# The carried row of a graph network's edge pass, added by a 128x128 product with the identity

**Profile.** The page is one execution under the profiler, slowest core; times in us unless marked ns, Lnnn a source line. Parts: engine busy times, 40 slices in busy tenths (PEclk is TensorE's granted clock), DMA queues, the critical chain, the costliest instruction groups (busy, mean ns, idle before and its releaser), DMA issues.

```text
span 2133.6 us, 24888 instructions
## 1 busy us (share of the span) xinstructions
PE 1677.0 (79%) x6790; PEld 1136.7 (53%) x6791; DVE 1112.6 (52%) x3188; ACT 1042.1 (49%) x2441; POOL 524.8 (25%) x544
## 2 busy tenths in 40 slices
PE   2179999954665767585757576899989999999998
PEld 1054444423333434343434343677777777977777
DVE  6867667744766676676676775554443000211011
ACT  0045555533554556554655464554536554554443
POOL 3400000026665656565656550000000000000000
PEclk8589999975888988797989898999999999999999
DMA  5215555563443535453545434333324333363432
GB/s 152 54 44 188 198 184 192 196 200 99 122 122 101 164 96 154 113 154 105 137 117 144 130 110 157 108 125 96 122 78 126 111 118 108 108 204 125 137 114 76
DMA packets 283919, 276.81 MB, mean 130 GB/s; under 512 B 77249, under 2 KB 252182, under 8 KB 283510
## 3 DMA queue, kind: packets, MB, share of 16 engines
q1 hardware_dynamic: 238022, 173.52, 26.8%
q0 software_dynamic: 23952, 66.46, 12.1%
q10 hardware_dynamic: 21792, 35.10, 4.5%
HBM read 188.02 MB, written 86.96 MB: 129 GB/s over the span
## 4 chain that ended last, share of the span: by engine, by line
PE 59%; DVE 16%; issue 7%; another core or an unknown queue 7%; ACT 3%; DMA 1%; SPq 0%; ACTq 0%; DVEq 0%
PE PS L1472 27%; PE PS L1835 10%; PE PS L302 6%; PE PS L1897 6%; PE PS L1455 4%; PE PS L1445 4%; DVE side L290 2%; DVE side L292 2%; DVE stg L2137 1%; DVE work L2146 1%; ACT work L1701 1%; ACT a_pe L1364 1%; DVE carried L2119 1%; DVE top L2131 1%
## 5 line engine op out<-in xcount | busy, mean ns | idle before, releaser
L1640 POOL DMA_INDIRECT work<-feat_tab,fidx_i x499 | 481.7, 965 | 689.1 <-issue 500.6
L1472 PE MATMUL PS<-a_pe,y_hi 128*128 128x512 f32 (+3 forms) x1440 | 550.5, 389 | 11.8 <-ACT a_pe L1364 11.8
L1472 PE MATMUL PS<-a_pe,y_lo 128*128 128x512 f32 (+2 forms) x1392 | 518.4, 375 | 0.0
L1364 ACT ACTIVATE a_pe<-a_in 128x1536 fp32r<-128x1536 f16 (+2 forms) x240 | 319.7, 1336 | 285.7 <-PE PS L1472 274.2
L1701 ACT ACTIVATE work<-work 128x64 f32<-128x64 f32 x1344 | 334.5, 335 | 33.3 <-issue 33.1
L1897 PE MATMUL PS<-work,stg 128*128 128x260 f32 x1008 | 311.0, 462 | 1.9 <-ACT work L1701 1.8
L1472 PEld LDWEIGHTS PS<-a_pe,y_hi 128*128 128x128 f32 (+1 forms) x1440 | 271.9, 189 | 69.5 <-ACT a_pe L1364 13.5
L310 ACT ACTIVATE counts<-PS 128x512 f16<-128x512 f32 x235 | 136.3, 595 | 316.9 <-PE PS L302 148.8
L1472 PEld LDWEIGHTS PS<-a_pe,y_lo 128*128 128x128 f32 x1392 | 263.0, 189 | 50.4 <-issue 5.7
L292 DVE TENSOR_SCALAR side<-iota_c,pairs_in 128x512 f16<-128x512 f16 x705 | 246.4, 349 | 0.0
L1897 PEld LDWEIGHTS PS<-work,stg 128*128 128x128 f32 x1008 | 218.6, 228 | 47.1 <-issue 6.0
(11 more groups left out here) (267 smaller groups left out, 1660.3 us busy)
## 6 DMA issues: line engine op xcount, KB each, us to landing
a_in<-a_tab SPq DMA_DIRECT2D x162, 384.0 KB, 3.2
feat_tab<-stg ACTq DMA_DIRECT2D x120, 260.0 KB, 2.1
a_tab<-counts SPq DMA_DIRECT2D x235, 128.0 KB
work<-feat_tab,fidx_i POOLq DMA_INDIRECT x499
a_in<-a_tab SPq DMA_DIRECT2D x27, 288.0 KB, 2.9
a_in<-a_tab SPq DMA_DIRECT2D x27, 220.5 KB, 2.8
h_tab<-outs SPq DMA_DIRECT2D x42, 130.0 KB
a_in<-a_tab SPq DMA_DIRECT2D x18, 256.0 KB
```

Source lines behind the costliest of these rows:

```text
L1364: act.activation(a_pe[:, load % A_PE, 0:whole, 0:n], a_in[:, load % A_IN, 0:whole, 0:n], ACT.Copy).then_inc(s_conv, 1)
L1472: mm = pe.matmul(SUMS(ug, n)[:, f, :], y[0:rows_of, kb, f * P:(f + 1) * P], a_pe[0:rows_of, load % A_PE, kb % KB, 0:n], start=(kb == 0 and ...
L1640: pool.indirect_dma_start(out=ring[:, s, 0:FE], out_offset=None, in_=feat_tab[:, :], in_offset=bass.IndirectOffsetOnAxis(ap=idx, axis=0)). ...
```

**Old kernel.**

| what | us |
|---|---|
| median of 3 runs | 1977.29 (1975.55 to 1984.16) |
| span of the profiled execution | 2133.6 |
| edge pass in the profiled execution, about | 515 to 1303 |
| busy in 700 to 900 us: TensorE, VectorE, ScalarE, GpSimd | 131.65, 142.84, 111.55, 117.85 |
| TensorE's granted clock, 700 to 900 us | 0.85 |
| TensorE's granted clock, 1400 to 2133 us | 0.99 |

**Reference program.**

```python
h = jnp.maximum(_layernorm(x, axis=-1), 0.0)
# attention layer, R = 8 relations, H = 4 heads of 64
feat_all = jnp.einsum('ni,rhid->rnhd', h, conv_weights)
feat_src_e = feat_all[edge_type, edge_src]
feat_dst_e = feat_all[edge_type, edge_dst]
el = jnp.sum(feat_src_e * attn_l[edge_type], axis=-1)
er = jnp.sum(feat_dst_e * attn_r[edge_type], axis=-1)
e = jax.nn.leaky_relu(el + er, negative_slope=0.2)
m = jax.ops.segment_max(e, edge_dst, num_segments=3750)
ex = jnp.exp(e - m[edge_dst])
denom = jax.ops.segment_sum(ex, edge_dst, num_segments=3750)
alpha = ex / denom[edge_dst]
x = x + (segment_sum(alpha[..., None] * feat_src_e, edge_dst).reshape(3750, 256) + h_bias)
# then layer norm, relu, and three layers with mean aggregation over the same edges:
agg = jax.ops.segment_sum(h[src], dst, num_segments=n) / deg
h = jax.nn.relu(agg @ W_agg[l] + h @ W_self[l] + b_hid[l])
```

**Patch.** The tile `carried` becomes a 128-row square, zeroed once ahead of the pass, of which VectorE goes on writing row 0. Line 1920 multiplies it by the 128x128 identity and adds the product to all 128 rows of the bank, where it used to multiply a 1x1 one by the 1-row tile and add to row 0 alone. The engines' common start waits for one buffer more.

```diff
-        carried = sb("carried", [1, RW])
+        carried_sq = sb("carried_sq", [P, RW])
+        carried = carried_sq[0:1, :]
...
             @block.scalar
             def _(act):
-                act.wait_ge(s_in, 8)
+                act.wait_ge(s_in, 9)
...
             @block.tensor
             def _(pe):
-                pe.wait_ge(s_in, 8)
+                pe.wait_ge(s_in, 9)
...
                     quarter_sum(i, j, 2)
                     pe.wait_ge(s_rs, num(i, j, 2, 2))
                     settle(pe, i)
-                    pe.matmul(PS[0:1, out_bank(i, j), 0:EXT], ones[0:1, 0:1], carried[:, 0:EXT], start=False, stop=True,
+                    pe.matmul(PS[:, out_bank(i, j), 0:EXT], ident[:, :], carried_sq[:, 0:EXT], start=False, stop=True,
                               skip_group_check=True).then_inc(s_grp, 1)
...
                 dve.memset(fac[:, :], 1.0).then_inc(s_in, 1)
-                dve.wait_ge(s_in, 7)
+                dve.memset(carried_sq[:, :], 0.0).then_inc(s_in, 1)
+                dve.wait_ge(s_in, 8)
...
             @block.sync
             def _(sp):
-                sp.wait_ge(s_in, 8)
+                sp.wait_ge(s_in, 9)
```

**Outcome.** The edit hardly moved the run time (-0.38%).

The changed kernel takes 1968.16 us in the median (18 runs, 1960.85 to 1975.91), the kernel before 1975.56 us in the same comparison (18 runs, 1968.28 to 1984.16). The ratio is 0.9962 with a 95% interval of 0.9948 to 0.9976: 7.5 us or 0.38% faster, 4.7 to 10.3 us by the interval.

What follows compares the result with a forecast made beforehand. TensorE was not taken as the edge pass's limit: scores wait for gathered rows, with an unknown queue the chain's largest part. Saving 1.3 us, less zeroing of at most about 0.67 us, gave about -1 us: 1977.3 to 1976 us, range 1963 to 1984.

Steps and rivals of the forecast that it cites:

- the size of the term: At the end of each edge-pass step, the new pair of passes saves about 0.03 us, 1.3 us over 42 steps.
- that idle time would take up most of it: In the edge pass, TensorE's 155.6 us idle before the score transposes takes up most of a 1.3 us saving or 5.9 us loss.
- The rival, a higher clock: In the edge pass, full-array passes keep the clock up: summing passes save 18 us, to 1959 us; over 0.5% faster: 0.26.

**Why the forecast was right about the time and wrong about two of its steps.**

The forecast was 1976 us, no difference of over 0.5%, with a range of 1963 to 1984 us. The kernel came out at 1968.16 us, 0.38% faster. Range and class held, but the forecast saving was 1 us and the measured one 7.5 us. That the class held is in part luck: a saving seven times the forecast's stayed just under 0.5%, and the interval of the ratio reaches 0.52%.

**The main cause.** A 1x1 product between 128x128 products stops TensorE from loading weights ahead, on both sides of it. In a trace of the kernel before, the weight-load unit stood idle for 0.34 us before the one-by-one weights and for 0.44 us before those of the window behind them; with the 128x128 identity the weights load 0.22 us ahead of their pass and no load shows an idle mark. From the start of a step's last quarter of sums to the window behind the carried row it took 2.478 us before and 2.296 us after, in 33 and 38 of the 40 steps that have such a window; the others ran at the lower clock. 0.182 us times 42 is 7.6 us, and 7.5 us (4.7 to 10.3) were measured. With the 128x128 product kept and a 1x1 product of 4 zero columns put behind it, the kernel took 1977.65 us, ratio to before 1.0000 (0.9982 to 1.0018), and the gain was gone.

That 7.6 and 7.5 us agree so closely is partly luck. The chain of waits has the old pair in only 19 of the 42 steps, and in the two traces compared the 40 stretches together fell from 110.3 to 95.0 us, of which 0.182 us a step makes 7.3; the rest is fewer steps at the lower clock, two in place of seven.

**First missed step: the size of the term.** The forecast took 0.53 us for the old product's pair of passes and 0.50 us for the new one's, a saving of 0.03 us a step. The new pair takes 0.44 us. The 0.50 came from dividing eight passes' span of 2.02 us by eight; but that span ends with the modelled end of the last pass, 0.38 us long, while the passes start about 0.23 us apart, since each overlaps the one before. That is 0.09 us a step. The other 0.09 us lay ahead of the old pair: it began 1.951 us behind the start of the quarter, the new pair 1.858 us. The forecast looked at the pair alone, from its first start to its successor's, and the delay before the first start was charged to the quarter. Reading the weight loads beside the passes would have shown it.

**Second missed step: that idle time would take up most of it.** The forecast read 155.6 us of idle TensorE before the next scores as room, from a trace in which the edge pass was held up. In an undisturbed trace of the kernel before TensorE still waits 99.5 us for scores (505 to 1125 us). After the change it waits 105.8 us, so a part of what it saved did turn into waiting, but the greater part of a change at this place reaches the end. A second identity product, of zeros, lengthens the step's end by 0.44 us, 18.4 us over the pass, and made the kernel 13.8 us slower by the ratios, whatever part of that came by the clock. Two loops close through TensorE ahead of that idle time. VectorE can build the next windows only when TensorE has used the last ones, and only behind them does it come to the next scores: its wait for TensorE to use the windows fell from 11.5 to 2.9 us. GpSimd can gather into a buffer only when its quarter has been summed: its wait for that fell from 15.0 us (18 times) to 4.2 us (4 times), and the 499 gathers ran from the first to the last in 640.8 us in place of 646.8 us. These are single traces, but both waits are longer in all the slower kernels than in the changed one (table below). Idle time in front of an engine is room only if nobody whose work ends that idle time waits for it.

**The rival, a higher clock.** The forecast's strongest way to another side was that full-array passes keep the granted clock up, for 1959 us. Two runs speak against full-array work as the cause: with the 128x128 product kept and only the small 1x1 product behind it the gain was gone, and with a second 128x128 product the kernel took 1983.99 us, more than before by a ratio of 1.0032 (1.0012 to 1.0051), at a granted clock no lower than before.

| at the end of each step | step's end, us | kernel, us | VectorE's wait for windows, us | GpSimd's wait for summed quarters, us | summing passes, us | granted clock |
|---|---|---|---|---|---|---|
| 128x128 product | 2.296 | 1968.16 | 2.9 | 4.2 | 274.6 | 0.935 |
| 1x1 product (before) | 2.478 | 1975.56 | 11.5 | 15.0 | 284.6 | 0.931 |
| 128x128, then 1x1 of 4 columns | 2.508 | 1977.65 | 8.6 | 9.6 | 279.8 | 0.932 |
| 1x128 product | 2.584 | 1981.6 | 15.8 | 23.5 | 285.6 | 0.929 |
| 128x128 twice | 2.734 | 1983.99 | 24.3 | 23.9 | 285.0 | 0.934 |

The kernel's time is a median of 10 to 18 runs, the clock the mean of the whole run over 10 to 29 timed runs, and the rest is from one trace each. The time goes with the length of the step's end, and the summing passes are slower in all four slower kernels, with and without a 128x128 product for the carried row, since more of them run at the lower of the two clock levels. So the clock did rise a little with the change. Whether part of the 7.5 us comes from that, as a result of shorter steps, stays open.

**Which side of the tile matters.** With row 0 of the identity alone, a 1x128 product that writes all 128 rows of the bank, the kernel took 1981.6 us, slower than before by a ratio of 1.0032 (1.0014 to 1.0051). The load unit was idle for 0.34 us before its weights, as before the 1x1's, and its weights take longer to load. So one row of the array with all columns is no remedy; of the tiles tried here only the full one is.

The Trainium skill, "TensorEngine Tiling (Array Packing)", section Key Properties, says that a change of the tiling mode drains TensorE. If a 1x1 product among 128x128 ones is such a change, the traces here agree, with 0.18 us at the higher clock for a 1x1 product in place of a 128x128 one, and 0.21 us for one of 4 columns added between two of full size.

**What to carry to other kernels.**

A tiny product in a stream of full-size ones is not cheap because its tile is tiny: compare its place in the stream, from the start of the work before to the start of the work behind, and read the weight loads' idle marks. Where TensorE's queue is on the path, filling the operand with zeros to the stream's own size was faster here than computing only what is needed, as long as the square is zeroed once and the zero rows stay untouched. Line 1884, which picks the old row with a single column of weights (128x1), shows the same 0.44 us of idle load unit before the window behind it in the changed kernel:

```profile
800.77 0.09 PEld L1884 LDWEIGHTS PS<-outs,dsel 128*1 128x1 f32 x2
801.30 0.33 PEld L302 LDWEIGHTS PS<-side 128*128 128x128 f16 x3 [0.44 <-issue]
```

Widening it wasn't tried. GpSimd's wait for summed quarters is down to 4.2 us in that trace, so how much of a further saving would reach the end can't be read from this case.

**What the runs showed of the hardware.**

Weights of a 128x128 product load while 128x128 passes ahead of them run (load starts 0.22 us before its pass); those of a 1x1 or a 1x128 product behind such passes start with their own pass, after 0.34 us of idle load unit. The 128x128 load behind a 1x1 or a 128x1 product of 260 columns comes after 0.44 us of idle load unit, behind a 1x128 one after 0.34 us. A load of 1x128 weights took 184 ns in the median, one of 128x128 190 ns, one of 1x1 76 ns. The Trainium skill, "TensorE: Matmul & The Clock Gate", section LDWEIGHTS (loading the stationary operand), says that the load's time goes by its columns and not by its rows; 184 beside 190 ns agrees.
